# Attention rounds of an audio-tower kernel: the later parts' steps placed behind VectorE's own round, their small products at TensorE's round end

## Chip, cores and metric

The kernel runs on one core of a Trainium2 chip, as one program with hand-written semaphores. The metric is the device time of one execution in microseconds (us). Each engine (TensorE, VectorE, ScalarE, GpSimd, and SyncE for transfers) takes its own instructions strictly in the order in which they are written; an instruction that waits for a semaphore holds everything behind it on that engine.

## What is computed

64 sequences of 30 patches each (80 mel bands x 8 frames) are embedded to 256 channels and normed by row. Then comes an attention layer whose linear maps are "bit-linear": the input is normed over a whole sequence, rounded to 8-bit steps per row, and multiplied with ternary weights. Then a layer of 8 experts, of which each row uses the best two. Cut to what matters here:

```python
h = layernorm(patches(x) @ W + b) * gamma + beta
z = layernorm(h)                                   # by row

def bitlinear(x, w):                               # mean and variance over (rows, channels) of a sequence
    x_norm = (x - mean) * rsqrt(var + 1e-5)
    return act_quant(x_norm) @ weight_quant(w).T   # round to +-127 by row; weights in {-1, 0, 1} * scale

q, k, v = (heads(bitlinear(z, w)) for w in (w_q, w_k, w_v))      # 16 heads of 16
attn = softmax(q @ k.T * 16 ** -0.5)
h = h + bitlinear(merge(attn @ v), w_o)
h = h + experts(layernorm(h))                      # top 2 of 8, 256 -> 1024 -> 256
```

## The kernel before

**Tiles and parts.** Four sequences, padded to 32 rows each, make a tile of 128 rows; there are 16 tiles (TILES) and four parts of four tiles (QT = 4). Norms, factors and rounding are done by part, attention by tile.

**Rounds.** `rounds` (line 121) writes the attention for each engine as a software pipeline: for n from -2 to 18 it goes through the words of the engine's order (lines 112 to 115). "score+0" means that round n does `score` of tile n, "mix-2" that it does `mix` of tile n-2. The word "within" stands for the steps of the later parts, listed by round in PE_WITHIN, ACT_WITHIN, DVE_WITHIN and POOL_WITHIN (lines 95 to 99). So parts 1 to 3 are normed and rounded in between the attention of earlier tiles.

**One tile's attention.** TensorE turns the rounded tile (`turn`, line 469, into PSUM bank 0), ScalarE copies it out (`turned`, L696), TensorE makes q and k (`project_qk`, L483), ScalarE takes them (L712) and, with GpSimd, masks k by head (L718, L793); TensorE makes the scores (L513) and v (L495); VectorE scales the scores (L1037), takes their maximum (L1042, which first waits until GpSimd has centred the tile before, since there is one buffer of maxima) and spreads half of v (L1057), ScalarE the other half (L703); GpSimd subtracts the maximum (`centre`, L798), ScalarE takes the exponentials (L728), TensorE turns the probabilities (L524), ScalarE copies them (L724), TensorE mixes with v (L535), and VectorE divides (`attend`, L1047 and L1048).

**One part's steps**, by the letter that the lists use, on VectorE: a `token_moments` (ending in the request of a root, L903), b `tokens`, c `row_moments` (the same), d `normed_squares`, e `batch_var`, f `row_and_batch_factors`, g `to_int_factor`, s `scale_layouts`, h `round_int`, r `read_scales`. GpSimd takes the roots that a, c and e ask for (L818); f, b and d wait for them. ScalarE norms four tiles after f (L679) and scales them after g (L687). TensorE has two small steps for a part: d, the product that averages a variance over a sequence (L439), read by VectorE's e, and s, the two products that lay the scales out (L460, L461), read by VectorE's r. Tiles of a part can be turned after its h, and scaled after its r.

**Where the small products lie.** In the kernel before, the layouts of the scales (and the variance of part 3) lie in bank 5, which the scores use too. TensorE's "within" comes ahead of `score`, and `score` waits until VectorE has read the layouts:

```python
DVE_ROUND = "attend-3 within scale+0 spread_v+0"
```

```python
for used in scores_bank:
    pe.wait_ge(*used)
```

After the rounds follow the second norm, the output projection, routing, and 37 passes of the experts' loop.

Of the kernel before, what the change touches and what calls it, by code (L numbers as in the profile page):

```python
# [13 lines left out]
D, NH, HD = 256, 16, 16  # L14
E, FF = 8, 1024
P = 128
PADN = 32
QT = 4
BPT = P // PADN
# [29 lines left out]
def constants():  # L49
# [42 lines left out]
POOL_START = "a0 c0 a1 e0 c1".split()  # L92


PE_WITHIN = {1: "d2", 2: "s1", 5: "d3", 6: "s2", 9: "s3"}
ACT_WITHIN = {-1: "f1", 0: "g1", 3: "f2", 4: "g2", 6: "f3", 7: "g3"}
DVE_WITHIN = {-2: "e1", -1: "f1 a2", 0: "g1 b2 c2", 1: "h1 s1 d2", 2: "e2 r1 a3", 3: "f2 b3 c3", 4: "g2 d3", 5: "e3 h2 s2", 6: "r2 f3",
              7: "g3", 8: "h3 s3", 9: "r3"}
POOL_WITHIN = {-2: "e1", -1: "a2", 0: "c2", 2: "e2 a3", 3: "c3", 5: "e3"}
AFTER_ATTENTION = """c0 c1 c2 d0 d1 c3 d2 e0 d3 e1 f0 f1 g0 e2 e3 f2 g1 h0 f3 g2 t0 h1 o0 h2 g3 t1 x0 o1 t2 h3 y0 x1 o2  # L100
    t3 y1 x2 o3 y2 y3 x3""".split()

# [1 line left out]
def follow(order, steps):  # L104

    for step in order:
        if step[0] in steps:
            steps[step[0]](int(step[1:]))

PE_ROUND = "project_qk+1 turn+2 turn_probs-2 within score+0 project_v+0 mix-2"
ACT_ROUND = "take_qk+1 take_probs-2 exps-1 mask_act+1 spread_v+0 turned+2 within"
DVE_ROUND = "attend-3 within scale+0 spread_v+0"
POOL_ROUND = "centre-1 mask_pool+1 within"


LEADS = range(-3, 3)


def rounds(order, steps, within={}, within_steps={}):

    order = [w.replace("+", " ").replace("-", " -").split() for w in order.split()]
    for n in range(-max(LEADS), TILES - min(LEADS)):
        for name, *lead in order:
            if name == "within":
                follow(within.get(n, "").split(), within_steps)
            elif 0 <= n + int(lead[0]) < TILES:
                steps[name](n + int(lead[0]), (n + int(lead[0])) % AB)

# [32 lines left out]
def build(nc, xp, wt, rows, attn_w, gate_w, gate_b, w1, b1, w2, b2, const_in, out):  # L163
# [7 lines left out]
    with ctx:  # L171
# [8 lines left out]
        H = sb("H", [P, TILES, D])  # L180
# [77 lines left out]
        PS = [ctx.enter_context(nc.psum_tensor(f"PS{i}", [P, 512], f32)) for i in range(5)]  # L258
# [8 lines left out]
        psM = [PS[3 + q][:, 0:QT] for q in range(TILES // QT)]  # L267
        psL = PS[3]
        psA = PS[7][:, 0:G * (GD + GH)].rearrange("p (g c) -> p g c", g=G)
        psE = [PS[i][:, 0:D] for i in (1, 6, 0, 7)]  # L270
        psVar = [PS[2][:, 0:QT]] * 3 + [PS[5][:, 256:256 + QT]]
        psAbs = PS[5][:, 256:260]
        psRep = PS[5][:, 256:256 + QT * BPT]
        psSame = PS[5][:, 384:384 + QT * PADN]
        WB = H[:, :, :].rearrange("p t d -> p (t d)").rearrange("p (u k h) -> p u k h", u=2, k=KC)
        HB = HC // 2
        psH = [[PS[1 + 2 * u + half][:, :].rearrange("p (h n) -> p h n", h=HB) for half in range(2)] for u in range(2)]
# [21 lines left out]
        s_scales_read = sem("scales_read")  # L299
        s_quantised = sem("quantised")  # L300
        s_q_turned = sem("q_turned")
        s_qT = sem("qT")
# [9 lines left out]
        s_s_scaled = sem("s_scaled")  # L312
# [44 lines left out]
        s_var = {k: sem(f"var_{k}") for k in KINDS}  # L357
# [13 lines left out]
        def free(eng, semaphore, n):  # L371

            if not (isinstance(n, int) and n <= 0):
                eng.wait_ge(semaphore, n)
# [44 lines left out]
        def _(pe):  # L419
# [18 lines left out]
                pe.wait_ge(s_part_sums, means[0])  # L438
                mm(ps[q], const(C_MEAN, P), SM[:, row, QT * q:QT * (q + 1)], start=True, stop=True).then_inc(s_batch_means, 1)  # L439

            scores_next = [0]
            scores_bank = []

            def batch_var(q):
                pe.wait_ge(s_const_in, 16)
                free(pe, s_var["batch"], q)
                if q == 3:
                    free(pe, s_s_scaled, scores_next[0])
                    scores_bank.append((s_var["batch"], 4))
                batch_mean(psVar, q)  # L450

            def scale_layouts(q):
                pe.wait_ge(s_abs_read, 1)
                if q >= 2:
                    pe.wait_ge(s_var["batch"], 4)
                pe.wait_ge(s_scale_diag, 2 * q + 2)
                free(pe, s_scales_read, 2 * q)
                free(pe, s_s_scaled, scores_next[0])
                scores_bank.append((s_scales_read, 2 * q + 2))
                mm(psRep, const(C_REP, P), DV[:, QT * q:QT * (q + 1), :].rearrange("p t b -> p (t b)"), start=True, stop=True)  # L460
                mm(psSame, const(C_SAME, P), SIG[:, QT * q:QT * (q + 1), :].rearrange("p t n -> p (t n)"),  # L461
                   start=True, stop=True).then_inc(s_scale_rep, 1)
# [3 lines left out]
            def turn(t, ps):  # L466

                for k in range(KC):
                    last = mm(ps[:, k, :], QI[:, t, k * P:(k + 1) * P], IDB[:, :], start=True, stop=True)
                return last  # L470

            def turn_tile(t, u):
                pe.wait_ge(s_quantised, t // QT + 1)
                free(pe, s_qT, t)
                turn(t, psT).then_inc(s_q_turned, 1)

            def project_qk(t, u):
# [21 lines left out]
            def score(t, u):  # L499
                pe.wait_ge(s_qk_taken, t + 1)  # L500
                pe.wait_ge(s_k_masked_act, t + 1)
                pe.wait_ge(s_k_masked_pool, t + 1)
                free(pe, s_s_scaled, t)
                for used in scores_bank:
                    pe.wait_ge(*used)
                scores_bank.clear()
                scores_next[0] = t + 1
                for g in range(QG):
                    for i in range(RG):
                        rows_i = slice(i * RK, (i + 1) * RK)  # L510
                        for j in range(BPT):
                            r = slice(j * PADN, (j + 1) * PADN)
                            last = mm(psPair[r, i, g * RH * PADN:(g + 1) * RH * PADN], QK[u][rows_i, 0, g, r], KX[u][rows_i, g, :, r],  # L513
                                      start=True, stop=True)
                last.then_inc(s_scored, 1)

            def turn_probs(t, u):
                pe.wait_ge(s_probs, t + 1)
                free(pe, s_pT, t)
                if t == 0:  # L520
                    pe.wait_ge(s_var["batch"], 3)
                for g in range(G):
                    at = (g % RG * QG + g // RG) * GH
                    last = nc.tensor.transpose(psPT[:, g, :], S[u][:, at:at + GH, :].rearrange("p h n -> p (h n)"), const(C_IDENT, P))  # L524
                last.then_inc(s_p_turned, 1)

            def mix(t, u):
# [4 lines left out]
                for j in range(BPT):  # L532
                    r = slice(j * PADN, (j + 1) * PADN)
                    for g in range(G):
# [5 lines left out]
            pe.wait_ge(s_ones, 1)  # L540
            pe.wait_ge(s_biased, TILES)
            rounds(PE_ROUND, {"project_qk": project_qk, "project_v": project_v, "turn": turn_tile, "score": score,
                              "turn_probs": turn_probs, "mix": mix}, PE_WITHIN, {"d": batch_var, "s": scale_layouts})

            copied = [None, None]

# [47 lines left out]
            n = 0  # L594
# [71 lines left out]
        def _(act):  # L666
# [7 lines left out]
            def norm(kind, src):  # L674

                def step(q):
                    act.wait_ge(s_factors[kind], q + 1)
                    for t in tiles_of(q):
                        last = nc.scalar.activation(X[:, t, :], src[:, t, :], ACT.Identity, scale=tile_col(8, t), bias=tile_col(9, t))  # L679
                    last.then_inc(s_normed[kind], 1)  # L680
                return step

            def to_int_range(first, tiles):
                def step(q):
                    act.wait_ge(s_to_int, first + q + 1)
# [40 lines left out]
            def exps(t, u):  # L726
# [2 lines left out]


            rounds(ACT_ROUND, {"spread_v": spread_v, "take_qk": take_qk, "mask_act": mask_act, "turned": turned, "take_probs": take_probs,
                               "exps": exps}, ACT_WITHIN, {"f": norm("batch", H), "g": to_int_range(0, QT)})

            def take_turned_out(q):
                for pair in (2 * q, 2 * q + 1):
# [50 lines left out]
        def _(pool):  # L786
# [35 lines left out]
            roots = {"a": inverse_root("token"), "c": inverse_root("row"), "e": inverse_root("batch")}  # L822
# [1 line left out]
            pool.wait_ge(s_const_in, 16)  # L824
            follow(POOL_START, roots)
            lay_ones(0)
            rounds(POOL_ROUND, {"mask_pool": mask_pool, "centre": centre}, POOL_WITHIN, roots)
            follow(AFTER_ATTENTION, {"e": inverse_root("batch2"), "g": to_int_range, "o": inverse_root("row2")})


# [49 lines left out]
        def _(dve):  # L880
# [144 lines left out]
            for j in range(2):  # L1025
                v.memset(PS[3 + j][:, :], 0.0).then_inc(s_v_cleared, 1)
            dve.wait_ge(s_rows_in, 16)
            pre = {"p": add_bias, "a": token_moments, "w": ternary, "b": tokens, "c": row_moments, "d": normed_squares, "e": batch_var,
                   "f": row_and_batch_factors, "g": to_int_factor(0, "batch"), "s": scale_layouts, "h": round_int(0), "r": read_scales}
# [35 lines left out]
            def drain(q):  # L1065
                if q in DRAIN:
# [2 lines left out]

            step.wait()  # L1070
            rounds(DVE_ROUND, {"spread_v": spread_v, "scale": scale_scores, "attend": attend},
                   {**DVE_WITHIN, 16: "o0", 17: "o1", 18: "o2"}, {**pre, "o": drain})

            def out_squares(q):
                dve.wait_ge(s_batch_means, asked[q])
# [204 lines left out]
```

## Time and profile before

| | us |
|---|---|
| median of 3 runs | 527.91 |
| lowest, highest | 527.49, 528.74 |
| the profiled execution | 526.41 |
| its span, first to last instruction | 524.5 |

| engine | busy us | share of the span |
|---|---|---|
| TensorE | 422.2 | 81% |
| VectorE | 251.7 | 48% |
| GpSimd | 224.8 | 43% |
| ScalarE | 180.8 | 34% |

The page of the profile gives the busy time of each engine over the whole span. These shares average over stages: start and embedding (to some 50 us from the span's start), attention rounds (some 50 to 142), second norm and routing (to some 240), and the experts' loop. For a change in the rounds only the stretch from 50 to 142 us is read: first the busy time by window, then each engine's instructions in order of time, with the idle time before them and what ended it.

### The profile page before, as it was taken

How to read it: one execution, taken by the hardware profiler on the slowest of the kernel's cores; microseconds unless marked ns; L12 is line 12 of the kernel's file. 1: busy time of each engine (PE TensorE's matmuls, PEld its weight loads, DVE VectorE, ACT ScalarE, POOL GpSimd, SP SyncE). 2: the span in 40 equal slices, each digit the busy share in tenths (PEclk: the TensorE clock that was granted, in tenths of full speed). 3: DMA queues.
4: the chain of work that ended last, by engine and by line, in shares of the span. 5: the costliest groups of instructions: out<-in, count | busy, mean ns of one | idle time of the engine just before them, and what ended most of it. 6: DMA issues, size and time to landing. Idle time of an engine off the chain costs nothing.

```text
span 524.5 us, 12203 instructions
## 1 busy us (share of the span) xinstructions
PE 422.2 (81%) x4064; PEld 380.9 (73%) x4065; DVE 251.7 (48%) x672; ACT 180.8 (34%) x521; POOL 224.8 (43%) x263
## 2 busy tenths in 40 slices
PE   5987387789723485048999999999999999999991
PEld 4876275677621374037999999999999999999990
DVE  1798969875968864963133223332223322233210
ACT  1004537877344231000423333233332333323330
POOL 1123544665233110274344555545555545555522
PEclk9989558999955575569999999999999999999996
DMA  8539900000090219801111212121211222211210
GB/s 316 166 102 382 363 2 3 4 3 6 19 304 0 80 50 239 263 1 30 22 32 32 40 25 36 34 40 32 40 25 30 40 36 38 32 31 33 32 17 0
DMA packets 25180, 39.08 MB, mean 75 GB/s; under 512 B 3228, under 2 KB 19228, under 8 KB 24892
## 3 DMA queue, kind: packets, MB, share of 16 engines
q1 hardware_dynamic: 18044, 29.85, 16.9%
q0 software_dynamic: 7104, 8.79, 10.0%
q8 instruction: 21, 0.34, 0.3%
q14 instruction: 11, 0.09, 0.1%
HBM read 30.63 MB, written 8.91 MB: 75 GB/s over the span
## 4 chain that ended last, share of the span: by engine, by line
PE 64%; DVE 21%; issue 4%; ACT 4%; POOL 3%; DMA 2%; ACTq 0%; SPq 0%; DVEq 0%; POOLq 0%
PE PS L629 25%; PE PS L637 24%; DVE ST L896 3%; PE PS L427 3%; PE PS L535 2%; PE PS L583 2%; PE PS L618 2%; DVE SM L930 1%; DVE H L989 1%; POOL X L835 1%; PE PS L524 1%; PE PS L483 1%; PE PS L513 1%; ACT X L679 1%; POOL SM L818 1%
## 5 line engine op out<-in xcount | busy, mean ns | idle before, releaser
L629 PEld LDWEIGHTS PS<-XGT,H 128*128 128x128 f32 x1184 | 137.9, 192 | 3.4 <-issue 1.6
L629 PE MATMUL PS<-XGT,H 128*128 128x128 f32 x1184 | 138.3, 275 | 1.2 <-ACT XGT L754 1.2
L853 POOL DMA_INDIRECT out<-Y,SIDX x37 | 87.9, 2376 | 103.5 <-issue 82.6
L1213 DVE TENSOR_TENSOR Y<-PS,B 128x256 f32<-128x256 f32 x37 | 15.7, 424 | 161.8 <-PE PS L637 161.8
L754 ACT ACTIVATE XGT<-PS 128x256 f32<-128x256 f32 x37 | 14.2, 384 | 190.2 <-PE PS L618 190.2
L637 PE MATMUL PS<-W,HT 128*128 x304 | 68.8, 379 | 0.0
L637 PE MATMUL PS<-W,QI 128*128 x288 | 65.1, 379 | 0.0
L1221 DVE COPY H<-W 128x2048 f32 x37 | 45.4, 1228 | 36.0 <-PE PS L629 33.3
L637 PEld LDWEIGHTS PS<-W,HT 128*128 128x128 f32 x304 | 56.4, 190 | 6.9
L637 PEld LDWEIGHTS PS<-W,QI 128*128 128x128 f32 x288 | 53.3, 190 | 6.5
L818 POOL TENSOR_TENSOR SM<-SM,CO 128x4 f32<-128x4 f32 x20 | 21.5, 1080 | 78.6 <-DVE SM L903 78.6
L844 POOL DMA_INDIRECT XG<-normed_rows,SIDX x37 | 38.6, 1044 | 29.8 <-POOL SIDX L841 29.8
L763 ACT ACTIVATE HT<-PS,B 128x128 f32<-128x128 f32 x152 | 41.5, 382 | 10.8 <-issue 7.7
L427 PE MATMUL PS<-W 128*128 128x256 f32 x160 | 39.2, 412 | 5.5 <-DMA W<-in_xp 5.5
L763 ACT ACTIVATE QI<-PS,B 128x128 f32<-128x128 f32 x144 | 39.2, 383 | 7.4 <-issue 7.4
L427 PEld LDWEIGHTS PS<-W 128*128 128x128 f32 x160 | 33.2, 209 | 10.4 <-DMA W<-in_wt 5.1
L841 POOL COPY SIDX<-TAKE 128x1 uint32 (+1 forms) x37 | 27.0, 729 | 8.4 <-DVE GIVE L1205 5.1
L793 POOL TENSOR_SCALAR W<-W,CO 128x256 f32<-128x256 f32 x48 | 23.5, 508 | 10.3 <-ACT W L712 10.2
L535 PE MATMUL PS<-W 128*32 128x68 f32 x512 | 25.2, 236 | 3.3 <-ACT W L724 2.6
L535 PEld LDWEIGHTS PS<-W 128*32 128x32 f32 x512 | 22.6, 116 | 4.8 <-ACT W L724 3.3
L835 POOL TENSOR_TENSOR X<-X,FACT 128x592 bf16<-128x592 bf16 x6 | 12.8, 2164 | 26.8 <-DVE X L1188 26.8
L798 POOL TENSOR_TENSOR W<-W 128x480 f32<-128x480 f32 x16 | 16.0, 1001 | 18.0 <-DVE W L1042 15.2
(160 smaller groups left out, 513.5 us busy)
## 6 DMA issues: line engine op xcount, KB each, us to landing
W<-in_w SPq DMA_DIRECT2D x16, 1024.0 KB, 11.7
W<-in_xp SPq DMA_DIRECT2D x16, 320.0 KB, 3.0
normed_rows<-X SPq DMA_DIRECT2D x4, 512.0 KB, 3.0
out<-H SPq DMA_DIRECT2D x4, 480.0 KB, 7.6
W<-in_attn_w SPq DMA_DIRECT2D x1, 1024.0 KB, 9.7
B<-in_b SPq DMA_DIRECT2D x1, 1024.0 KB, 20.1
W<-in_wt SPq DMA_DIRECT2D x1, 640.0 KB, 3.8
XG<-normed_rows,SIDX POOLq DMA_INDIRECT x37, 2.8
```

The costliest lines, as they stand in the source:

```text
L427: last = mm(psE[t % 4], XP[t % XPB][:, k, :], WT[:, k, :], start=k == 0, stop=k == 4)
L535: last = mm(psA[r, g, :], PT[:, g, r], VX[u][:, j, g, :], start=True, stop=True)
L629: last = mm(psH[u][half][:, h, :], WB[:, u, k, c:c + P], XGT[:, u, k, :], start=k == 0, stop=k == KC - 1)
L637: last = mm(psY[u], HT[u][:, h, :], W2[:, e, h, :], start=h == 0, stop=h == HC - 1)
L763: last = nc.scalar.activation(HT[u][:, c, :], psH[u][half][:, h, :], ACT.Relu, bias=B1[:, bass.ds(e * HC + c, 1)])
L793: last = pool.tensor_scalar(KX[u][:, :, h, :], QK[u][:, 1], CO[:, C_SLOTMASK + h:C_SLOTMASK + h + 1], 0.0, ALU.mult, ALU.add)
L818: pool.tensor_tensor(SM[:, 3, QT * q:QT * (q + 1)], SM[:, 2, QT * q:QT * (q + 1)], const(C_MHALF, QT), ALU.pow).then_inc(s_dev[kind], 1)
L835: pool.tensor_tensor(TILE1[:, f, k], TILE1[:, 0, k], FACT[:, f - 1, k, :].unsqueeze(2).to_broadcast([P, TILES, SLOT_TILES]), ALU.mult).the ...
L841: pool.tensor_copy(SIDX[:, 0, u:u + 1], TAKE[:, bass.ds(t, 1)]).then_inc(s_take_idx, 1)
L844: pool.indirect_dma_start(XG[:, u, :], None, xs, bass.IndirectOffsetOnAxis(ap=SIDX[:, 0, u:u + 1], axis=0)).then_inc(s_xg_in[u], 16)
L853: pool.indirect_dma_start(out_rows, bass.IndirectOffsetOnAxis(ap=SIDX[:, 1, u:u + 1], axis=0), Y[:, u, :], None, bounds_check=B * NP - 1, ...
L1221: v.tensor_copy(WB[:, u], W1[:, bass.ds(e, 1), :, :].rearrange("p o k h -> p (o k) h")).then_inc(s_w1_staged, 1)
```

## The change

VectorE does its own round (scale, spread) first, and the later parts' steps behind it; e and r, which TensorE waits for, get a word of their own, "early", behind `attend` and ahead of `scale`. TensorE's small products move to the end of its round. They and the weights' sum now lie in bank 0 beside the turned tiles, at other columns; the product waits until ScalarE has copied the last turned tile, and the next `turn` waits for their reader, in place of the next `score`. The embedding uses bank 5 where it used bank 0. The steps are dealt to other rounds: the last one, r3, moves from round 9 to round 11. Every step consists of the same instructions as before.

```diff
-PE_WITHIN = {1: "d2", 2: "s1", 5: "d3", 6: "s2", 9: "s3"}
-ACT_WITHIN = {-1: "f1", 0: "g1", 3: "f2", 4: "g2", 6: "f3", 7: "g3"}
-DVE_WITHIN = {-2: "e1", -1: "f1 a2", 0: "g1 b2 c2", 1: "h1 s1 d2", 2: "e2 r1 a3", 3: "f2 b3 c3", 4: "g2 d3", 5: "e3 h2 s2", 6: "r2 f3",
-              7: "g3", 8: "h3 s3", 9: "r3"}
-POOL_WITHIN = {-2: "e1", -1: "a2", 0: "c2", 2: "e2 a3", 3: "c3", 5: "e3"}
+PE_WITHIN = {2: "d2 s1", 6: "d3 s2", 10: "s3"}
+DVE_EARLY = {3: "r1 e2", 7: "r2 e3", 11: "r3"}
+ACT_WITHIN = {-1: "f1", 0: "g1", 3: "f2", 4: "g2", 7: "f3", 8: "g3"}
+DVE_WITHIN = {-2: "e1", -1: "f1", 0: "g1 a2", 1: "h1 s1 b2 c2 d2", 2: "a3", 3: "f2 b3", 4: "g2 c3", 5: "h2 s2 d3",
+              7: "f3", 8: "g3", 9: "h3 s3"}
+POOL_WITHIN = {-2: "e1", 0: "a2", 1: "c2", 2: "a3", 3: "e2", 4: "c3", 7: "e3"}
...
-PE_ROUND = "project_qk+1 turn+2 turn_probs-2 within score+0 project_v+0 mix-2"
+PE_ROUND = "project_qk+1 turn+2 turn_probs-2 score+0 project_v+0 mix-2 within"
 ACT_ROUND = "take_qk+1 take_probs-2 exps-1 mask_act+1 spread_v+0 turned+2 within"
-DVE_ROUND = "attend-3 within scale+0 spread_v+0"
+DVE_ROUND = "attend-3 early scale+0 spread_v+0 within"
 POOL_ROUND = "centre-1 mask_pool+1 within"
...
-        psE = [PS[i][:, 0:D] for i in (1, 6, 0, 7)]
-        psVar = [PS[2][:, 0:QT]] * 3 + [PS[5][:, 256:256 + QT]]
-        psAbs = PS[5][:, 256:260]
-        psRep = PS[5][:, 256:256 + QT * BPT]
-        psSame = PS[5][:, 384:384 + QT * PADN]
+        psE = [PS[i][:, 0:D] for i in (1, 6, 5, 7)]
+        psVar = [PS[2][:, 0:QT]] * 2 + [PS[0][:, 256:256 + QT]] * 2
+        psAbs = PS[0][:, 256:260]
+        psRep = PS[0][:, 288:288 + QT * BPT]
+        psSame = PS[0][:, 384:384 + QT * PADN]
...
             def batch_var(q):
                 pe.wait_ge(s_const_in, 16)
                 free(pe, s_var["batch"], q)
-                if q == 3:
-                    free(pe, s_s_scaled, scores_next[0])
-                    scores_bank.append((s_var["batch"], 4))
+                if q >= 2:
+                    free(pe, s_qT, turned[0])
+                    turn_bank.append((s_var["batch"], q + 1))
                 batch_mean(psVar, q)

             def scale_layouts(q):
                 pe.wait_ge(s_abs_read, 1)
-                if q >= 2:
-                    pe.wait_ge(s_var["batch"], 4)
                 pe.wait_ge(s_scale_diag, 2 * q + 2)
                 free(pe, s_scales_read, 2 * q)
-                free(pe, s_s_scaled, scores_next[0])
-                scores_bank.append((s_scales_read, 2 * q + 2))
+                free(pe, s_qT, turned[0])
+                turn_bank.append((s_scales_read, 2 * q + 2))
...
             def turn_tile(t, u):
                 pe.wait_ge(s_quantised, t // QT + 1)
                 free(pe, s_qT, t)
+                for used in turn_bank:
+                    pe.wait_ge(*used)
+                turn_bank.clear()
+                turned[0] = t + 1
                 turn(t, psT).then_inc(s_q_turned, 1)
...
             def score(t, u):
...
-                for used in scores_bank:
-                    pe.wait_ge(*used)
-                scores_bank.clear()
-                scores_next[0] = t + 1
...
             def turn_probs(t, u):
...
                 if t == 0:
-                    pe.wait_ge(s_var["batch"], 3)
+                    pe.wait_ge(s_var["batch"], 2)
```

`rounds` itself now takes any number of such lists by name, here "within" and "early".

## Rows read from the trace of the kernel before

**Rows 1.** Windows view: us, then busy us (instructions) by engine, granted clock.

```profile
core 0: us, PE busy (x) PEld busy (x) DVE busy (x) ACT busy (x) POOL busy (x), PEclk, DMA share, GB/s
90.00:92.00 2.00, 1.05 (x11) 0.75 (x8) 1.95 (x4) 1.71 (x4) 0.69 (x1) 1.00 0.00 0
```

**Rows 2.** Timeline, VectorE: start, duration, instruction; idle time before it, what ended it.

```profile
67.85 0.66 DVE L1037 TENSOR_TENSOR W<-PS,W 128x480 f32<-128x480 f32 x1 [1.85 <-PE PS L513]
72.51 0.23 DVE L1021 TENSOR_SCALAR W<-PS,AL 128x16 f32<-128x16 f32 x1 [2.64 <-PE PS L461]
...
96.65 0.23 DVE L1021 TENSOR_SCALAR W<-PS,AL 128x16 f32<-128x16 f32 x1 [0.38 <-PE PS L461]
...
101.49 1.22 DVE L930 TENSOR_REDUCE SM<-X 128x4 f32<-128x1024 f32 x1 [0.51 <-ACT X L679]
...
110.49 0.23 DVE L1021 TENSOR_SCALAR W<-PS,AL 128x16 f32<-128x16 f32 x1 [0.69 <-PE PS L461]
...
111.89 0.66 DVE L1037 TENSOR_TENSOR W<-PS,W 128x480 f32<-128x480 f32 x1 [0.91 <-PE PS L513]
...
115.33 0.66 DVE L1037 TENSOR_TENSOR W<-PS,W 128x480 f32<-128x480 f32 x1 [0.87 <-PE PS L513]
```

**Rows 3.** Timeline, VectorE: f1's end, h3, and the rest of round 10.

```profile
51.89 0.16 DVE L916 SCALAR_TENSOR_TENSOR SM<-MV,SM 128x4 f32<-128x4 f32 x1
...
106.03 0.68 DVE L946 TENSOR_SCALAR QI<-X 128x1024 bf16<-128x1024 f32 x1
...
116.59 0.68 DVE L1057 TENSOR_TENSOR W<-PS,W 128x512 f32<-128x512 f32 x1
117.19 0.25 DVE L1047 RECIPROCAL W<-PS 128x16 f32<-128x16 f32 x1
117.47 0.43 DVE L1048 TENSOR_TENSOR X<-PS,W 128x256 f32<-128x256 f32 x1
```

**Rows 4.** Timeline, TensorE: rounds 0, 2, 5, 6 and 10.

```profile
53.91 1.10 PE L513 MATMUL PS<-W 64*32 64x128 f32 x32
...
70.34 0.42 PE L469 MATMUL PS<-IDB,QI 128*128 128x128 bf16 x2
70.55 1.06 PE L524 MATMUL PS<-CO,W 128*128 128x128 f32 x4
...
92.66 0.67 PE L513 MATMUL PS<-W 64*32 64x128 f32 x32 [1.51 <-DVE SM L903]
...
96.15 0.47 PE L461 MATMUL PS<-W,CO 128*128 128x128 f32 x2
...
113.44 0.62 PE L483 MATMUL PS<-W 128*128 128x128 bf16 x8
...
114.01 0.61 PE L524 MATMUL PS<-CO,W 128*128 128x128 f32 x4
114.55 0.67 PE L513 MATMUL PS<-W 64*32 64x128 f32 x32
```

**Rows 5.** Timeline, GpSimd: part 3's root, and the centring behind it.

```profile
84.84 1.01 POOL L818 TENSOR_TENSOR SM<-SM,CO 128x4 f32<-128x4 f32 x1 [4.52 <-DVE SM L903]
86.12 1.00 POOL L798 TENSOR_TENSOR W<-W 128x480 f32<-128x480 f32 x1 [0.27 <-DVE W L1042]
```

**Rows 6.** Timeline, ScalarE: part 3's norm and scaling, and a round's first and last instruction.

```profile
99.39 2.07 ACT L679 ACTIVATE X<-H,SM 128x256 f32<-128x256 f32 x4
...
104.18 1.72 ACT L687 ACTIVATE X<-X,SM 128x256 f32<-128x256 f32 x4
...
122.28 0.60 ACT L712 ACTIVATE W<-PS 128x512 f32<-128x512 f32 x1 [1.37 <-PE PS L483]
...
124.94 0.39 ACT L696 ACTIVATE W<-PS 128x256 bf16<-128x256 f32 x1
```

**Rows 7.** Timeline, VectorE: the same instruction of f2 and of b3.

```profile
79.45 0.42 DVE L912 SCALAR_TENSOR_TENSOR SM<-SM 128x4 f32<-128x4 f32 x1
...
80.83 0.16 DVE L912 SCALAR_TENSOR_TENSOR SM<-SM 128x4 f32<-128x4 f32 x1
```

More of the change, by code:

```diff
@@ L108, in follow, with rounds @@
             steps[step[0]](int(step[1:]))
-PE_ROUND = "project_qk+1 turn+2 turn_probs-2 within score+0 project_v+0 mix-2"
+PE_ROUND = "project_qk+1 turn+2 turn_probs-2 score+0 project_v+0 mix-2 within"
 ACT_ROUND = "take_qk+1 take_probs-2 exps-1 mask_act+1 spread_v+0 turned+2 within"
-DVE_ROUND = "attend-3 within scale+0 spread_v+0"
+DVE_ROUND = "attend-3 early scale+0 spread_v+0 within"
 POOL_ROUND = "centre-1 mask_pool+1 within"
 LEADS = range(-3, 3)
-def rounds(order, steps, within={}, within_steps={}):
+def rounds(order, steps, within_steps={}, **within):
     order = [w.replace("+", " ").replace("-", " -").split() for w in order.split()]
@@ L125, in rounds @@
         for name, *lead in order:
-            if name == "within":
-                follow(within.get(n, "").split(), within_steps)
+            if name in within:
+                follow(within[name].get(n, "").split(), within_steps)
             elif 0 <= n + int(lead[0]) < TILES:
@@ L439, in batch_mean @@
                 mm(ps[q], const(C_MEAN, P), SM[:, row, QT * q:QT * (q + 1)], start=True, stop=True).then_inc(s_batch_means, 1)
-            scores_next = [0]
-            scores_bank = []
+            turned = [0]
+            turn_bank = []
             def batch_var(q):
@@ L542, in _ @@
             rounds(PE_ROUND, {"project_qk": project_qk, "project_v": project_v, "turn": turn_tile, "score": score,
-                              "turn_probs": turn_probs, "mix": mix}, PE_WITHIN, {"d": batch_var, "s": scale_layouts})
+                              "turn_probs": turn_probs, "mix": mix}, {"d": batch_var, "s": scale_layouts}, within=PE_WITHIN)
             copied = [None, None]
@@ L731, in _ @@
             rounds(ACT_ROUND, {"spread_v": spread_v, "take_qk": take_qk, "mask_act": mask_act, "turned": turned, "take_probs": take_probs,
-                               "exps": exps}, ACT_WITHIN, {"f": norm("batch", H), "g": to_int_range(0, QT)})
+                               "exps": exps}, {"f": norm("batch", H), "g": to_int_range(0, QT)}, within=ACT_WITHIN)
             def take_turned_out(q):
@@ L826, in _ @@
             lay_ones(0)
-            rounds(POOL_ROUND, {"mask_pool": mask_pool, "centre": centre}, POOL_WITHIN, roots)
+            rounds(POOL_ROUND, {"mask_pool": mask_pool, "centre": centre}, roots, within=POOL_WITHIN)
             follow(AFTER_ATTENTION, {"e": inverse_root("batch2"), "g": to_int_range, "o": inverse_root("row2")})
@@ L1071, in _ @@
             rounds(DVE_ROUND, {"spread_v": spread_v, "scale": scale_scores, "attend": attend},
-                   {**DVE_WITHIN, 16: "o0", 17: "o1", 18: "o2"}, {**pre, "o": drain})
+                   {**pre, "o": drain}, early=DVE_EARLY, within={**DVE_WITHIN, 16: "o0", 17: "o1", 18: "o2"})
             def out_squares(q):
```

## Prediction

> **What bounds the kernel now.** I read three views in this order. The windows show where to look: in the heavy rounds VectorE is busy nearly without a break (1.95 of 2.00 us) while TensorE is at half that [rows 1], so up to round 9 or so VectorE's queue sets the pace. Then VectorE's instructions in order of time, with their idle time. From the first score on there are seven waits of note before the scores of tile 10 are scaled at 115.33, and they sum to 1.85 + 2.64 + 0.38 + 0.51 + 0.69 + 0.91 + 0.87 = 7.85 us [rows 2]. The first five stand at the part steps: VectorE waits for scores that TensorE holds back behind d2, for the layouts s1, s2, s3, and once for ScalarE's norm. The last two belong to rounds with nearly no part steps left, where TensorE and ScalarE set the pace and VectorE has about a microsecond to spare in each. Third, the other engines in order of time, for what VectorE will wait for in the new order.
>
> One fact carries the argument: every step has the same instructions as before. As long as VectorE sets the pace, the time at which its last part step ends is its work, unchanged, plus its idle time. So I list the idle time that goes and the idle time that comes, by walking through the new lists with the old durations. VectorE's own round costs 1.26 (scale and maximum) + 0.60 (spread) + 0.28 + 0.35 (attend) = 2.49 us, from starts of its rows [rows 2, 3]. A hop from one engine to the next I take at 0.1.
>
> **What goes.** All seven waits, 7.85 us, since TensorE's d and s no longer stand ahead of the scores. They are taken out here and come back below where the new order makes them.
>
> **What comes, step by step.**
>
> A. Round 0. f1 ends at 52.05 [rows 3]; before, a2, g1, b2 and c2 followed at once. Now VectorE waits first for the scores of tile 0, which end at 53.91 + 1.10 = 55.01 [rows 4]. Nothing covers this: 3.05 us idle.
>
> B. Round 1 ends "b2 c2 d2". d2 needs the root that c2 has just asked of GpSimd; before, scale, spread, h1 and s1 lay between. The root takes 1.01 [rows 5]; with two hops 1.2 us idle. Behind VectorE's wait stands only the scale of tile 2.
>
> C. Round 3 begins "r1 e2", and TensorE's turn of tile 5 now waits for both. The scores of tile 3 stand behind it, and VectorE's next instruction waits for these. At the slow clock: turn 0.2, probabilities 0.9, scores 1.1 [rows 4], two hops: 2.4 us. At the full clock 0.1 + 0.54 + 0.67 + 0.2 [rows 4] = 1.5 us. I take 2.4, since TensorE has two idle stretches of 2 to 3 us just before (it waits for d2, then for e2), and in the kernel before it ran slow after such stretches; 1.5 is the other end.
>
> D. Round 4 ends "g2 c3". GpSimd's root for c3 stands ahead of its centring of tile 4, and VectorE's maximum of tile 5 waits for that centring. From c3's request GpSimd needs 1.01 + 1.00 [rows 5] and two hops, 2.2 us; VectorE meanwhile has one attend and one scaling, 1.3 us. 0.9 idle. The same pattern in rounds 0 and 2 is covered by the four long instructions that end a.
>
> E. Round 7: r2 waits for s2, now at the end of TensorE's round and behind ScalarE's copy of tile 8: 0.3 idle.
>
> F. Round 7 again: as C, behind r2 and e3, at the full clock: 1.5.
>
> G. Rounds 8 to 10. ScalarE's norm (2.07) and scaling (1.72) of part 3 go into rounds 7 and 8; a plain round of ScalarE takes 122.28 to 125.33, 3.05 us [rows 6], and the scores of the next tile come behind it by TensorE's 1.78 (113.44 to 115.22 [rows 4]). From the scaling of tile 7 to that of tile 10: 1.86 + 0.86 (f3), then 2.07 + 3.05 + 1.78 + hops = 7.05 to tile 9, then 4.5 to tile 10, where the scaling of the part fills ScalarE's round again: 14.3 us. VectorE's work in it: three rounds 7.5, f3 0.86, g3 1.22 [rows 2] and four small ones, 1.85, h3 0.68 [rows 3] and s3, together 1.2: 11.4 to 11.6. So 2.7 idle.
>
> Sum of A to G: 3.05 + 1.2 + 2.4 + 0.9 + 0.3 + 1.5 + 2.7 = 12.05; against 7.85, +4.2 us.
>
> H. Less stretching. Small instructions beside GpSimd's masks took 0.42 where they take 0.16 alone [rows 7]. In f2 and f3 some five are stretched so; in the walk neither falls beside a mask: -1.3. The other end is 0 (others are stretched instead), or -2.5 if all such stretches go.
>
> The Trainium skill, "SBUF — State Buffer", section "Who interferes with whom", says that a VectorE instruction with two SBUF inputs contends with a GpSimd one that reads SBUF, and that whichever comes second is blocked outright. By that rule f2, which now falls beside a centring, would keep its 0.7 us, and the sum would be 0.7 higher; no row here shows a small instruction beside a centring.
>
> I. At tile 10, r3 (0.4) is still to be done where it had been done before: -0.4. So the scaling of tile 10 comes 4.2 - 1.3 - 0.4 = 2.5 later, near 117.8.
>
> J. Rounds 10 and 11. s3 (0.47 and a smaller product, 0.6 [rows 4]) now stands in rounds where TensorE has hardly any idle time, and waits for ScalarE's copy that the next projection waits for anyway; r3 is hidden behind that projection. +0.6. If VectorE is late with r3, a full F, 1.5.
>
> From round 12 both kernels run alike; so do the drain, the second norm and the loop. SyncE's next transfer waits for the last attend and shifts with it; no moved step issues a DMA.
>
> **Edits at nothing.** The bank exchange in the embedding has as many banks as before. The first turn waits for r0, which ended when GpSimd's ones did; if not, one hop, 0.1. d2 and d3 wait for ScalarE's copy of the last turned tile, which TensorE's next instruction needs too; TensorE's d and s of parts 1 and 2 lie beside VectorE's a3 and spread 6, and where that cover is gone it is E.
>
> Total: +2.5 + 0.6 = +3.1, rounded to +3.0. The profiled execution of 526.41 would become 529.4; the median of the runs lies 1.5 above it, so 527.9 + 3.0 = 530.9 us.
>
> **Bounds.** Low ends together (C 1.5, D and E 0, G 1.2, H as taken): 3.1 + (-0.9 - 0.9 - 0.3 - 1.5) = -0.5. High ends: H at 0, +1.3; TensorE at the slow clock in F too, +0.9, and J at 1.5, +0.9: some +6, of which I expect no more than two to fall together, +5.3.
>
> **The rivals.**
>
> *Same* (19%): the low ends, 527.4 to 528.9. It needs GpSimd and ScalarE to be less in the way than the walk has them. For it: the walk adds over ten rounds and each lag may find slack. Against it: A and B have no cover at all, and together they are 4.25 of the 7.85 that go.
>
> *Faster* (15%): TensorE's head start carries through. By the walk TensorE reaches the scores of tile 5 at 89.8 (f2's factors 83.5, norm 2.07, ScalarE's round 3.05, TensorE 1.2), against 92.66 [rows 4], since it no longer waits in mid-round. If from round 5 on ScalarE's queue, not VectorE's, sets the length of a round as it does in rounds 9 and 10 now, this lead of 2.9 stays, less s3's 0.6: -2.2, 525.7 us. It decides in round 5 to 6: scores 5 to scores 6 in some 5 us and not 7.9. Against it: VectorE still owes h2, s2, d3 and the whole chain e3 to s3 then, and is busy 1.95 of 2.00 in just that place [rows 1].
>
> *Slower still* (8% above my range): clock and stretching at their high ends, 533.5 and up.
>
> *It doesn't do what it says*: the scores would still wait on bank 5's readers; the diff takes those waits out of `score`, so I give this no chance of its own.
>
> **How the numbers follow.** The forecast, slower by 1 to 5 us, holds 66%, the slower end of it above my range included. About 0.2% (1.05 us) is what a measurement of this kernel tells from no change. Faster 0.15, same 0.19, slower 0.66. The range reaches from the middle of the faster rival's ground, 526.5, to 533.2; the likeliest case alone has 529.0 to 533.2.
>
> **What would show it.** In the new profile: one idle stretch of VectorE near 3 us at about 52, ended by the scores (A); 1.2 us before d2, ended by GpSimd's root (B); 1.5 to 2.4 us before the scaling of tile 3 and 1.5 before that of tile 7, ended by scores (C, F); a maximum (L1042) waiting near 0.9 us for a centring (D); no waits of VectorE at r1 or at the scores of tile 1. Its scaling of tile 10 should lie near 117.8 against 115.33, and its total idle time up to there near 12 us against 7.85. I am wrong if A or C is covered, if rounds 8 to 10 show no idle time, or if the scores of tile 6 come within some 5 us of those of tile 5.

## The result and the profile after

The changed kernel takes 535.77 us (median; 534.83 to 536.68) against 527.94 us of the kernel before on the same chip: the ratio is 1.0151, with a 95% interval of 1.0118 to 1.0185. It is slower, as forecast, but by 7.8 us where 3.0 were forecast, and 535.77 lies above the range. The profiled execution took 534.83 us (span 532.9), 8.42 more than the one of before.

TensorE's last weights-times-V product (`mix`) closes the rounds. The timeline of TensorE, first of the kernel before, then of the changed one (start, duration, instruction; idle time before it and what ended it):

```profile
66.15 0.56 PE L439 MATMUL PS<-SM,CO 128*128 128x4 f32 x2 [8.12 <-DVE SM L999]
66.64 1.11 PE L513 MATMUL PS<-W 64*32 64x128 f32 x32
...
139.75 1.46 PE L535 MATMUL PS<-W 128*32 128x68 f32 x32 [0.69 <-ACT W L724]
```

```profile
80.65 0.37 PE L468 MATMUL PS<-IDB,QI 128*128 128x128 bf16 x2 [3.61 <-DVE SM L902]
80.82 1.06 PE L523 MATMUL PS<-CO,W 128*128 128x128 f32 x4
81.80 1.11 PE L512 MATMUL PS<-W 64*32 64x128 f32 x32
...
92.37 0.67 PE L512 MATMUL PS<-W 64*32 64x128 f32 x32
95.55 1.43 PE L534 MATMUL PS<-W 128*32 128x68 f32 x32 [2.17 <-DVE X L1047]
98.93 1.04 PE L486 MATMUL PS<-W 128*128 128x128 bf16 x8 [1.95 <-ACT W L695]
100.96 1.10 PE L512 MATMUL PS<-W 64*32 64x128 f32 x32
...
113.97 2.49 PE L534 MATMUL PS<-W 128*32 128x68 f32 x32 [2.36 <-ACT W L723]
...
147.81 1.46 PE L534 MATMUL PS<-W 128*32 128x68 f32 x32 [0.69 <-ACT W L723]
```

The rounds end at 147.81 instead of 139.75, 8.06 us later; only some 0.4 of the 8.42 lies elsewhere. The middle rows show step C as it was walked: the turn of tile 5 stands until VectorE is through r1 and e2 (3.61 idle), and the products of tile 1's probabilities and the scores of tile 3 follow one behind the other.

Now VectorE's queue, the timeline that answers to [rows 2]. All its waits from f1's end to the scaling of tile 10 stand here but one of 0.15, with three stretched instructions:

```profile
52.26 0.16 DVE L915 SCALAR_TENSOR_TENSOR SM<-MV,SM 128x4 f32<-128x4 f32 x1
55.62 0.66 DVE L1036 TENSOR_TENSOR W<-PS,W 128x480 f32<-128x480 f32 x1 [3.20 <-PE PS L512]
...
63.84 0.65 DVE L1041 TENSOR_REDUCE W<-W 128x16 f32<-128x480 f32 x1 [0.40 <-POOL W L797]
...
71.42 0.87 DVE L909 SCALAR_TENSOR_TENSOR SM<-SM 128x4 f32<-128x4 f32 x1 [1.21 <-POOL SM L817]
...
83.02 0.66 DVE L1036 TENSOR_TENSOR W<-PS,W 128x480 f32<-128x480 f32 x1 [2.71 <-PE PS L512]
...
84.88 0.58 DVE L909 SCALAR_TENSOR_TENSOR SM<-SM 128x4 f32<-128x4 f32 x1
...
96.94 0.65 DVE L1041 TENSOR_REDUCE W<-W 128x16 f32<-128x480 f32 x1 [0.98 <-POOL W L797]
...
98.71 0.97 DVE L1012 TENSOR_TENSOR W<-SM,CO 128x16 f32<-128x16 f32 x1
...
102.18 0.66 DVE L1036 TENSOR_TENSOR W<-PS,W 128x480 f32<-128x480 f32 x1 [0.80 <-PE PS L512]
...
104.47 0.26 DVE L1046 RECIPROCAL W<-PS 128x16 f32<-128x16 f32 x1 [0.35 <-PE PS L534]
...
107.61 0.66 DVE L1036 TENSOR_TENSOR W<-PS,W 128x480 f32<-128x480 f32 x1 [1.71 <-PE PS L512]
...
116.50 0.26 DVE L1046 RECIPROCAL W<-PS 128x16 f32<-128x16 f32 x1 [1.35 <-PE PS L534]
...
118.74 0.66 DVE L1036 TENSOR_TENSOR W<-PS,W 128x480 f32<-128x480 f32 x1 [1.53 <-PE PS L512]
...
123.21 0.66 DVE L1036 TENSOR_TENSOR W<-PS,W 128x480 f32<-128x480 f32 x1 [0.46 <-PE PS L512]
```

The idle time sums to 14.85 us (before 7.85 [rows 2]). From f1's end to the scaling of tile 10 it was 123.21 - 52.42 = 70.79 us, so 55.94 of it was work; before, 115.33 - 52.05 = 63.28, of which 55.43 was work with r3's 0.41 in it. So VectorE had 7.0 us more idle time and took 0.9 us longer over the same steps. The rest: f1 ended 0.37 later (the start of the program varies by half a microsecond and more between all these kernels), r3 is still to be done (-0.4), and from tile 10 to the last mix it took 24.60 against 24.42, +0.2. Together 0.37 + 7.0 + 0.9 - 0.4 + 0.2 = 8.1.

The +0.2 is a difference of two larger terms. VectorE scales tile 11 at 127.99, 4.78 behind tile 10; before it was 3.75 (115.33 to 119.08 after a wait of 1.19), so round 11 with its r3 costs 1.0. From there to the last mix the changed kernel is 0.85 shorter, and 0.65 of that is a stop inside the mix of tile 9 in the profile of the kernel before, for which the profile names no releaser; the changed kernel's profile has none such. The two lines, after and before:

```profile
127.99 0.66 DVE L1036 TENSOR_TENSOR W<-PS,W 128x480 f32<-128x480 f32 x1 [1.60 <-PE PS L512]
```

```profile
121.09 0.60 PE L535 MATMUL PS<-W 128*32 128x68 f32 x7 [0.65 <-issue]
```

The longer work has its rows too, the groups by line and shape of VectorE, up to tile 10 (mean ns behind the busy time), first before, then after:

```profile
L910 DVE SCALAR_TENSOR_TENSOR SM<-SM 128x4 f32<-128x4 f32 x6 | 1.1, 189 | 0.0
L1013 DVE TENSOR_TENSOR W<-SM,CO 128x16 f32<-128x16 f32 x3 | 0.7, 229 | 0.0
```

```profile
L909 DVE SCALAR_TENSOR_TENSOR SM<-SM 128x4 f32<-128x4 f32 x6 | 2.5, 417 | 1.2 <-POOL SM L817 1.2
L1012 DVE TENSOR_TENSOR W<-SM,CO 128x16 f32<-128x16 f32 x3 | 1.3, 438 | 0.0
```

These two forms alone, which read two operands in SBUF, took 2.0 us more; the other forms together took 1.1 less. GpSimd's timeline of the changed kernel shows beside what:

```profile
71.28 1.00 POOL L797 TENSOR_TENSOR W<-W 128x480 f32<-128x480 f32 x1
72.25 1.39 POOL L792 TENSOR_SCALAR W<-W,CO 128x256 f32<-128x256 f32 x3
...
84.44 1.00 POOL L797 TENSOR_TENSOR W<-W 128x480 f32<-128x480 f32 x1 [2.02 <-DVE W L1041]
...
94.86 1.01 POOL L817 TENSOR_TENSOR SM<-SM,CO 128x4 f32<-128x4 f32 x1 [4.40 <-DVE SM L902]
95.85 0.99 POOL L797 TENSOR_TENSOR W<-W 128x480 f32<-128x480 f32 x1
...
98.18 1.47 POOL L797 TENSOR_TENSOR W<-W 128x480 f32<-128x480 f32 x1
```

d2's first instruction ends at 71.42 + 0.87 = 72.29, the centring beside it at 72.28. f2's ends at 85.46, its centring at 85.44; s2's at 99.68, its centring at 99.65. An instruction of 0.16 us ends when the centring does. Behind it three more of d2's small instructions take 0.42 each beside GpSimd's masks (72.25). The root at 94.86 with the centring right behind it is step D.

### The profile page after: what moved, and what is told of

Its sections match the earlier page's. It is cut to its first block, busy times and chain, and to the rows that moved or that the text cites. A ratio compares the mean times of both kernels' runs of the same rounds, so it can differ in the third digit from the quotient of the medians.

```text
span 532.9 us, 12206 instructions
## 1 busy us (share of the span) xinstructions
PE 427.0 (80%) x4064; PEld 384.9 (72%) x4065; DVE 252.6 (47%) x672; ACT 181.1 (34%) x521; POOL 224.1 (42%) x263
## 4 chain that ended last, share of the span: by engine, by line
PE 64%; DVE 21%; issue 5%; ACT 4%; POOL 3%; DMA 1%; ACTq 0%; SPq 0%; DVEq 0%; POOLq 0%
PE PS L628 25%; PE PS L636 23%; DVE ST L895 3%; PE PS L428 2%; PE PS L534 2%; PE PS L582 2%; PE PS L617 2%; PE PS L606 1%; PE PS L523 1%; DVE SM L929 1%; POOL X L834 1%; PE PS L486 1%; PE PS L512 1%; ACT X L678 1%; POOL SM L817 1%
## 5 line engine op out<-in xcount | busy, mean ns | idle before, releaser
L792 POOL TENSOR_SCALAR W<-W,CO 128x256 f32<-128x256 f32 x48 | 22.3, 482 | 21.0 <-ACT W L711 21.0
L486 PE MATMUL PS<-W 128*128 128x128 bf16 x128 | 12.8, 260 | 12.5 <-ACT W L695 12.5
```

Source lines behind the costliest of these rows:

```text
L486: last = mm(psQK[:, m, g, :], TQKV[:, m, k, g * P:(g + 1) * P], XQ[u][:, k, :], start=k == 0, stop=k == KC - 1)
L792: last = pool.tensor_scalar(KX[u][:, :, h, :], QK[u][:, 1], CO[:, C_SLOTMASK + h:C_SLOTMASK + h + 1], 0.0, ALU.mult, ALU.add)
```

## The experiments

All of them compute the same as the two kernels; `fill`, `before_warm` and `round_end_warm` add products whose results are overwritten unread. The start of the last mix is given beside the time, since the stage behind the rounds varies (last section), and how much of its shift is there already at f1's end, before the rounds. Both are read from one profile of each kernel, and they scatter too: `round_end` and `round_end_warm` have the same rounds, but from f1's end to the last mix they took 83.93 and 81.81 us; the kernel before and `before_warm` took 87.70 and 87.29. So of a shift that stands in one profile alone up to some 2 us can be chance; where it arises in the rounds is then the better evidence. The intervals of `c3_root_later` and `fill` overlap with that of the changed kernel, so what these two show rests on their profiles.

**Step A: a2 back ahead of the first round.**

```diff
-DVE_WITHIN = {-2: "e1", -1: "f1", 0: "g1 a2", ...
+DVE_WITHIN = {-2: "e1", -1: "f1 a2", 0: "g1", ...
-POOL_WITHIN = {-2: "e1", 0: "a2", ...
+POOL_WITHIN = {-2: "e1", -1: "a2", ...
```

> The changed kernel with one step put back: part 2's token moments (a2) run on VectorE in round -1, ahead of the first scaling, as in the kernel before, and GpSimd's root for them too. Theory (VectorE's idle time in the heavy rounds goes straight into the total): the idle stretch of 3.2 us before the scaling of tile 0 is filled, the wait of 0.4 us for the centring of tile 0 goes, all later scalings come 3.1 to 3.6 us earlier, and the time falls from 535.8 to about 532.5 (ratio to the kernel before 1.0085). Rival (idle time so early is made up later, since TensorE and ScalarE set the pace of rounds 5 to 11): 535 to 536, ratio 1.013 to 1.015.

531.85 us, ratio 1.0081 (1.0053 to 1.0109), last mix 144.07: 3.74 earlier, 0.17 of it at f1's end. In its timeline VectorE scales tile 0 without a wait:

```profile
55.67 0.65 DVE L1036 TENSOR_TENSOR W<-PS,W 128x480 f32<-128x480 f32 x1
```

The wait of 0.40 for the centring behind a2's root is gone with it. Step A with this wait costs 3.6 us, nearly half of the loss, and nothing behind it takes that back.

**Step D: c3's root behind the centring.**

```diff
-POOL_WITHIN = {..., 3: "e2", 4: "c3", 7: "e3"}
+POOL_WITHIN = {..., 3: "e2", 5: "c3", 7: "e3"}
```

> The changed kernel with GpSimd's root for part 3's row moments (c3) moved from the end of its round 4 to the end of its round 5, behind the centring of tile 4. Theory (the root ahead of the centring holds VectorE's maximum 0.98 us and ScalarE's exponentials 1.5 us, TensorE then idles 1.95 us before the projection of tile 7, and its clock falls, so that the scores of tile 6 run slow): the maximum of tile 5 does not wait, the projection of tile 7 comes some 1.9 us earlier and at the full clock (0.62 us and not 1.04), the scaling of tile 6 some 2.3 us earlier; time about 533.5 (535.8 less 2.0 to 2.6), ratio 1.0105. Rival (only the wait of the maximum counts, the clock is no matter): 0.9 to 1.0 less, 534.8, ratio 1.013.

534.02 us, 1.0117 (1.0092 to 1.0142), last mix 145.69: 2.12 earlier, 0.28 of it at f1's end. The 1.8 left arise where the edit is: the scaling of tile 6 comes 5.03 us behind that of tile 5 (95.20 to 100.23) instead of 6.86 (95.32 to 102.18). They are more than the 0.98 of the wait itself. Behind the wait hung the scores of tile 6: they now start at 99.40 and take 0.67, not at 100.96 and 1.10, and VectorE's 0.80 there is gone as well. So one wait of VectorE's is paid nearly twice: TensorE idles behind it and then runs at the lower clock.

**TensorE's clock.** Two series of products on memory that is free keep TensorE busy in its waits: 7 ahead of the projection of tile 7, 8 ahead of the mix of tile 6.

```diff
+FILL_QK, FILL_MIX = {7: 7}, {6: 8}
...
             def project_qk(t, u):
+                free(pe, s_qk_taken, t)
+                for _ in range(FILL_QK.get(t, 0)):
+                    mm(psQK[:, 0, 0, :], const(C_IDENT, P), const(C_IDENT, P), start=True, stop=True)
                 pe.wait_ge(s_qT, t + 1)
-                free(pe, s_qk_taken, t)
...
             def mix(t, u):
+                free(pe, s_attended, t)
+                for _ in range(FILL_MIX.get(t, 0)):
+                    mm(PS[7][:, 0:P], const(C_IDENT, P), const(C_IDENT, P), start=True, stop=True)
...
-                free(pe, s_attended, t)
```

> The changed kernel with idle work added to TensorE: 7 products 128x128x128 in float32 (some 1.9 us) into bank 1 ahead of the wait of the projection of tile 7, and 8 of them into bank 7 ahead of the wait of the mix of tile 6; nothing else is moved, and what they write is overwritten. Theory (TensorE's clock, which falls to 0.50 in its idle stretches at 97 and at 112 us, costs part of the loss): the granted clock stays at 1.00 from 88 to 124, the scores of tile 6 take 0.67 us and not 1.10, the mix of tile 6 1.43 and not 2.49, and although work is added the time falls by 1.5 to 2.7 us to about 533.7, ratio 1.011. Rival (the clock is no matter since VectorE sets the pace): no change or up to 0.5 us longer, 535.8 to 536.3, ratio 1.015 to 1.016.

534.88 us, 1.0139 (1.0106 to 1.0173); last mix 145.92, 1.89 earlier. f1 ends 0.53 earlier, but VectorE then waits for the scores of tile 0 and scales them at the same time, 55.57 against 55.62. The windows (columns as in [rows 1]) of the changed kernel, then of this one:

```profile
96.00:100.00 4.00, 2.05 (x39) 1.89 (x34) 3.02 (x7) 2.00 (x5) 3.65 (x5) 0.62 0.01 2
100.00:104.00 4.00, 4.00 (x98) 3.29 (x97) 3.02 (x9) 3.20 (x7) 1.79 (x4) 0.53 0.02 4
...
112.00:116.00 4.00, 2.03 (x30) 2.04 (x31) 3.01 (x8) 4.00 (x10) 2.34 (x4) 0.75 0.01 4
```

```profile
96.00:100.00 4.00, 3.74 (x54) 3.29 (x50) 3.08 (x7) 2.47 (x6) 3.60 (x5) 1.00 0.01 2
100.00:104.00 4.00, 3.46 (x109) 3.03 (x109) 3.79 (x12) 2.58 (x7) 2.40 (x4) 1.00 0.01 4
...
112.00:116.00 4.00, 3.18 (x81) 2.68 (x79) 3.10 (x7) 4.00 (x11) 2.37 (x4) 1.00 0.00 0
```

In the changed kernel TensorE is idle for 2.17 and 1.95 us ahead of 96 and 99, and the granted clock is 0.62 and 0.53 (near the lower level, 1.2 GHz); after the 2.36 us ahead of 114, 0.75. With the waits filled it is at 1.00 (2.4 GHz) in these windows, the scores of tile 6 take 0.67 instead of 1.10, and tile 6's mix takes 1.46 instead of 2.49. (From 92 to 96 it is 0.66 here and 1.00 in the changed kernel, and the scores of tile 5 take 1.11: the expectation of 1.00 from 88 on missed.) So in this profile the clock is worth 1.9 us in the rounds. Of the whole time 0.9 is gained, within the intervals: the stretch from the last mix to the loop's first product took 106.99 here against 104.98.

**The bank, alone.** Products still at the round's end, but in bank 5, so that the next `score`, not the next `turn`, waits for their reader; the embedding's banks are those of before as well.

```diff
-        psAbs = PS[0][:, 256:260]
-        psRep = PS[0][:, 288:288 + QT * BPT]
+        psAbs = PS[5][:, 256:260]
+        psRep = PS[5][:, 288:288 + QT * BPT]
...
             def turn_tile(t, u):
-                for used in turn_bank:
-                    pe.wait_ge(*used)
-                turn_bank.clear()
-                turned[0] = t + 1
...
             def score(t, u):
+                for used in scores_bank:
+                    pe.wait_ge(*used)
+                scores_bank.clear()
+                scored[0] = t + 1
```

> The changed kernel with the banks of the kernel before: the layouts and the variances of parts 2 and 3 in bank 5 beside the scores, still at TensorE's round end, behind VectorE's scaling of that tile; the next scores wait for their reader, not the next turn; the embedding in banks 1, 6, 0, 7. Theory (the turn, the turning of probabilities and the scores all stand behind r and e): turn and probabilities now run during the wait, the idle time before the scaling of tile 3 falls from 2.71 to about 1.3 us, that before tile 7 from 1.71 to about 0.9, some 0.2 in round 11; time about 533.4, ratio 1.0104. Rival (the place of the products, not the bank, is what costs): the same time as the changed kernel, 535 to 536.

532.64 us, 1.0087 (1.0056 to 1.0117); last mix 144.37: 3.44 earlier, 0.79 of it at f1's end. VectorE's scalings of tiles 3 and 7:

```profile
81.12 0.66 DVE L1036 TENSOR_TENSOR W<-PS,W 128x480 f32<-128x480 f32 x1 [1.45 <-PE PS L512]
...
104.75 0.66 DVE L1036 TENSOR_TENSOR W<-PS,W 128x480 f32<-128x480 f32 x1 [1.11 <-PE PS L512]
```

The waits fall from 2.71 to 1.45 and from 1.71 to 1.11: turn and probabilities run ahead, and only the scores stand behind r and e. So the exchange of banks is a loss of its own: bank 0's next writer comes earlier in TensorE's round than bank 5's.

**Step B: the long instructions between c2 and d2 again.**

```diff
-              1: "h1 s1 b2 c2 d2", 2: "a3", ...
+              1: "h1 s1 b2 c2", 2: "d2 a3", ...
-POOL_WITHIN = {..., 1: "c2", 2: "a3", ...
+POOL_WITHIN = {..., 2: "c2 a3", ...
```

> The changed kernel with part 2's normed squares (d2) moved on VectorE from the end of round 1 to behind the spread of tile 2, ahead of a3, and GpSimd's root for c2 moved from the end of its round 1 to its round 2, behind the centring of tile 1. Theory (d2's wait of 1.21 us for the root is all idle time, d2's small instructions are stretched by some 1.5 us since they run beside a centring and a mask, and ScalarE waits 3.75 us for that centring): no wait before d2, d2 in about 1 us and not 2.4, the scaling of tile 3 some 2.3 to 3 us earlier; time 533.2 (535.8 less 2.3 to 3), ratio 1.010. Rival (only the wait counts, the stretching goes elsewhere): 1.2 less, 534.6, ratio 1.0126.

533.04 us, 1.0075 (1.0045 to 1.0106), last mix 144.86: 2.95 earlier, 0.19 of it at f1's end. d2 runs without a wait and unstretched. But the centring now meets s1; VectorE, then GpSimd:

```profile
65.42 0.97 DVE L1012 TENSOR_TENSOR W<-SM,CO 128x16 f32<-128x16 f32 x1
...
72.73 0.15 DVE L909 SCALAR_TENSOR_TENSOR SM<-SM 128x4 f32<-128x4 f32 x1
```

```profile
64.87 1.49 POOL L797 TENSOR_TENSOR W<-W 128x480 f32<-128x480 f32 x1
```

s1 ends at 66.39 and the centring at 66.36. The 1.2 of B are real. Of the stretching about half only moved: d2's five instructions take 0.86 instead of 2.35, s1's two 1.09 instead of 0.29. Of the 2.95, 2.1 are there at the scaling of tile 3 (80.95 against 83.02); mix 6 also ran at the higher clock (1.46), which no row of the edit explains.

**The four together**, two of them put back (a2, the bank) and two moved to a place that neither kernel had (d2 with its root, c3's root), with the rest of the change as it is.

> The changed kernel with four places put back or moved at once: a2 ahead of the first scaling, d2 behind the spread of tile 2 and its root behind the centring, the root for c3 behind the centring, and the layouts in bank 5. The order of the rounds (VectorE's own round first, TensorE's products at its round end) is kept. Theory (the idle stretches on VectorE add up): the gains seen singly, 3.7 + 2.1 + 2.8 in the rounds and some 2.5 for d2, sum to about 11; 535.8 less 9 to 11 gives 525 to 527, no slower than the kernel before (527.6), ratio 0.995 to 0.999. Rival (part 3's chain from d3 in round 5 to r3 in round 11, by ScalarE's norm and scaling, then sets the pace, so that gains ahead of it overlap): 528 to 530, ratio 1.001 to 1.005.

525.84 us, 0.9953 (0.9927 to 0.9978), last mix 137.01. Without their starts the four gains alone sum to 3.57 + 1.84 + 2.65 + 2.76 = 10.82; together they give 147.81 - 137.01 - 0.28 = 10.52, so they add up within the scatter. (In the three runs that keep step A, f1's end is followed by the wait for tile 0's scores; counted from the scaling of tile 0 the four sum to 11.2.) With these four the change is slightly faster than the kernel before, so the loss is found, and what is left of the change then brings something.

**The half that pays.** The kernel before with one thing changed: TensorE's d and s at the end of its round, each in the round in which its input is ready. Lists of the other engines and the banks stay.

```diff
-PE_WITHIN = {1: "d2", 2: "s1", 5: "d3", 6: "s2", 9: "s3"}
+PE_WITHIN = {1: "d2 s1", 4: "d3", 5: "s2", 8: "s3"}
-PE_ROUND = "project_qk+1 turn+2 turn_probs-2 within score+0 project_v+0 mix-2"
+PE_ROUND = "project_qk+1 turn+2 turn_probs-2 score+0 project_v+0 mix-2 within"
```

> The kernel before with one part of the change alone: TensorE's small products at the end of its round (d2 and s1 in round 1, d3 in 4, s2 in 5, s3 in 8), in the banks of before; VectorE's, ScalarE's and GpSimd's lists are those of before. Theory (the waits of 1.85, 2.64, 0.38 and partly 0.69 us that the change removes are real, and its loss comes from VectorE's new order alone): the scores of tile 1 come near 58 and not 66.6, the waits of 1.85 and 2.64 us go, the scaling of tile 2 comes near 72 and not 76.4, and the time is 522.5 to 524, ratio 0.990 to 0.993, faster than both kernels. Rival (other waits on ScalarE and GpSimd take their place, as the idle time of TensorE in the rounds hides them): 526.5 to 528, ratio 0.998 to 1.001.

523.42 us, 0.9887 (0.9858 to 0.9917): the lowest ratio of all. The last mix starts at 135.40, 4.35 before that of the kernel before (0.58 of it at f1's end); this profile too has a stop without a releaser in the mix of tile 9, of 0.93. In the profile of `round_end_warm`, which has the same rounds and no such stop, the gain behind f1's end is 5.9 and not 3.8. Its TensorE and its VectorE:

```profile
61.85 1.11 PE L513 MATMUL PS<-W 64*32 64x128 f32 x32 [4.13 <-DVE W L1037]
```

```profile
65.46 0.66 DVE L1037 TENSOR_TENSOR W<-PS,W 128x480 f32<-128x480 f32 x1
...
67.50 0.23 DVE L1021 TENSOR_SCALAR W<-PS,AL 128x16 f32<-128x16 f32 x1
```

The scores of tile 1 start at 61.85 instead of 66.64, since they wait for the scaling of tile 0 only and no more behind d2; the 1.85 ahead of VectorE's scaling of tile 1 and the 2.64 ahead of r1 [rows 2] are both gone. Part of it is lost again to other waits, as the rival had it: 1.02 and 0.32 for the scores of tiles 5 and 6, and 1.24 instead of 0.51 for ScalarE's norm. The change has the same idea one round later, which is why its r needs a place of its own ahead of the scaling.

**More clock behind the rounds.** `before_warm` is the kernel before with 20 products in TensorE's wait ahead of the output projection of tile 10, where the granted clock is at 0.50; `round_end_warm` has both edits.

```diff
                 for t in tiles_of(q):
                     pe.wait_ge(s_oT, t // 2 + 1)
+                    for _ in range(20 if t == 2 * QT + 2 else 0):
+                        mm(PS[6][:, 0:P], const(C_IDENT, P), const(C_IDENT, P), start=True, stop=True)
```

> The kernel before with idle work added far behind the attention: 20 products 128x128x128 in float32 into an unused bank, in the wait of TensorE ahead of the output projection of tile 10 (4.55 us idle there). Theory (a second place where TensorE's clock decides: from the logits of part 0 on TensorE sets the pace, and whether it runs these at 0.50 or 1.00 differs from execution to execution, 16 logits' products taking 3.58 or 2.1 us; that is why the times of the kernels do not follow the ends of their rounds to the microsecond): at 1.00 throughout, the logits end some 3 us earlier; ratio 0.993 to 0.996. Rival (the clock falls again at once, or the added work delays the projection): ratio 0.999 to 1.002.

> The kernel before with TensorE's small products at its round end, as in the run round_end, and the 20 added products ahead of the output projection of tile 10. Theory (the two gains lie in different stages and add): round_end's 0.9887 less 3 to 6 us, ratio 0.978 to 0.983, some 518 us. Rival (the second is an accident of the clock that the added work doesn't steer): ratio 0.987 to 0.990.

527.14 us, 0.9994 (0.9969 to 1.0019), and 523.13 us, 0.9913 (0.9879 to 0.9947): nothing is gained alone, nor beside `round_end`. The timeline of `before_warm` tells why:

```profile
182.45 1.95 PE L585 MATMUL PS<-GW,XT 128*128 128x8 f32 x16 [0.25 <-ACT XT L746]
...
187.62 1.01 PE L565 MATMUL PS<-TO,XQT 128*128 128x256 bf16 x4 [1.68 <-DVE H L1095]
...
190.17 3.58 PE L585 MATMUL PS<-GW,XT 128*128 128x8 f32 x16
```

The logits' products of the first part take 1.95, but behind the next wait of 1.68 us the clock is down again and those of the other three parts take 3.58 each. In the profile of the kernel before the four parts took 2.33, 2.10, 3.17 and 3.59.

## Why the prediction was right in direction and short in size

- **A held**: 3.20 idle (3.05), and undoing it, with the 0.40 named below, gave back 3.57.
- **B held**: 1.21 (1.2).
- **C, D and F held**: 2.71 (2.4), 0.98 (0.9) and 1.71 (1.5), each ended by the instruction named. `bank5` shows that 1.26 of C and 0.60 of F are the price of the bank (the rest stays when the bank is changed), `c3_root_later` that D is the order of GpSimd's two instructions. In round 0, where D called the same pattern "covered", the maximum of tile 1 waits 0.40 for a centring behind a2's root. E was 0.15 (0.3).
- **The clock between D and F was left out.** After B to D, TensorE stands still twice for some 2 us; it then runs the scores of tile 6 at 1.10 and VectorE waits 0.80 + 0.35 that the walk does not have. In G the same happens behind ScalarE's norm (mix 6 at 2.49), and its idle time is 1.35 + 1.53 + 0.46 = 3.34 (2.7). The walk took the low clock in C and, as its high end, in F, where the products then ran at the full clock; between D and F and in G it took the full clock and did not ask whether the new idle stretches would lower it. `fill` puts these at 1.9 us.
- The idle terms together: 14.85 (12.05), +2.8.
- **H had the wrong sign**: VectorE's work became 0.9 longer, not 1.3 shorter, 2.2 us of the miss. The step counted the stretchings that go (f2 and f3 beside masks, 1.2 by the rows of its five instructions) and not those that come: d2 beside a centring and the masks behind it, f2, f3 and s2 beside centrings. The Trainium skill, "SBUF — State Buffer", section "Who interferes with whom", was quoted against this step (two SBUF inputs contend with a GpSimd instruction that reads SBUF, and the second is blocked outright), and the runs agree with it: the ends above fall within 0.03 us of the centrings' ends, and f3's 0.58 us end at 110.05, its centring at 110.04.
- **I held** (-0.4). **J** was 1.0 (0.6) in its own round; up to the last mix 0.2 of it is left, mostly because of the stop of 0.65 in the profile of the kernel before.
- **The sum**: predicted 3.1 for the rounds, 8.06 measured. Idle +2.8, work +2.2, a start 0.4 later, J -0.4: 5.0 of the difference.
- **The rivals.** *Faster* needed scores 5 to scores 6 in some 5 us: it was 100.96 - 92.37 = 8.6. *Same* needed the low ends; each of A to D lies at its predicted value or above. *Slower still* gave "clock and stretching at their high ends", 533.5 and up, as its mechanism and had 8%: that is the case that came.

What stays open: why mix 6 ran at the higher clock in `d2_cover`, where the stops inside the mix of tile 9 come from, and whether `round_end` with parts of VectorE's new order would be faster yet; no run here answers these.

## What to carry to other kernels

Where engines hand work on in hand-written lists, a small product that others wait for goes to the end of its engine's round in the round where its input is ready; moving the other engines' steps and the banks as well can cost more than that brings (0.9887 against 1.0151 here). For each wait that a new order makes, ask also what the idle engine runs behind it, and whether its clock is still up: the 0.98 us of one wait cost 1.8. And a step of tiny instructions that is moved must be held against what GpSimd does at its new place; stretching that goes in one place can come back in another.

## What was not expected of the hardware

The stage behind the rounds is not a constant that one can subtract. Its logits' products (16 of 128x8) take near 2.0 us at the full clock and 3.58 at 0.50, and which part gets which varies: part 1's are 2.10 in the profile of the kernel before and 3.58 in that of `fill`.

```profile
191.20 2.10 PE L583 MATMUL PS<-GW,XT 128*128 128x8 f32 x16
```

```profile
197.36 3.58 PE L587 MATMUL PS<-GW,XT 128*128 128x8 f32 x16
```

From the last mix to the loop's first product it took 104.61 us before, 104.98 after, 106.99 in `fill` and 108.25 in the profiled execution of `round_end` (525.68 us; its median is 2.3 lower). So between two profiled executions up to 3.6 us of a gain in the rounds can be missing from the total, and it took the rounds' own end, which scatters less, and the rows at each edit to see what it was worth.
